# Layer 2: sums copied by ScalarE and gated by GpSimd, residual added on TensorE

### What is the reference?

```
tn  = layernorm(t) * ln_g + ln_b                  # t: windows of x, 64 tokens x 128 channels
xi, z = split(tn @ W_in + b_in)                   # 256 channels each
xc  = silu(causal_conv4(xi)); dbl = xc @ W_x      # -> dr, Bm, Cm
delta = softplus(dr @ dt_w + dt_b)
h   = exp(delta * A) * h + (delta * xc) * Bm      # scan over 64 tokens, 16 states a channel
y   = sum_states(h * Cm) + xc * D
y   = y * silu(z)                                 # the gate
out = y @ W_out + b_out + x                       # the residual
```

### What was edited?

VectorE's gate (read `y_acc` from PSUM, times `z_silu`) becomes two steps: ScalarE copies `y_acc` to `y_gated` in SBUF, in its unit 2 ahead of the SiLU work of the next chunk, and GpSimd multiplies it in place by `z_silu`, in its unit 1 ahead of that unit's product. VectorE's residual becomes one more matmul of the projection, of x through the identity, and ScalarE copies the result back to x in its unit 5.

```diff
-            def project_out():
+            def project_out(n):
                 nc.tensor.matmul(PF[:, 0, :], out_b[:], ones_row[:], start=True, stop=False)
+                nc.tensor.matmul(PF[:, 0, :], ident[:], windows(X[:, cols(n)]).rearrange("p h n w -> p n h w"), start=False, stop=False)
                 for h in range(DH):
                     m = nc.tensor.matmul(PF[:, 0, :], w_out[:, h, :], YG[:, h, :], start=False, stop=(h == DH - 1))
...
                         if back:
-                            pe.wait_ge(gated, gt.next())
+                            pe.wait_ge(y_copied, yc.next())
                         for h in range(DH):
                             nc.tensor.matmul(PY[:, h, :], skip[:, h, :], XC[:, q, h, :], start=True, stop=False)
...
                         if back:
-                            pe.wait_ge(zs_done, zs.value())
-                            project_out()
+                            if more:
+                                pe.wait_ge(zs_done, zs.value())
+                            pe.wait_ge(gated, gt.next())
+                            project_out(i - 1)
...
         def _(act):
+            def take_sums():
+                accd.n += UNITS
+                act.wait_ge(acc_mm, accd.value())
+                nc.scalar.copy(YG[:], PY[:]).then_inc(y_copied, 1)
+
+            def residual(n):
+                act.wait_ge(op_mm, opm.next())
+                nc.scalar.copy(windows(X[:, cols(n)]), by_window(PF[:, 0, :])).then_inc(added, 1)
...
                     elif more:
                         decays(1 - q, v + 2 - UNITS)
+                    if v == 2 and back:
+                        take_sums()
+                    if v == 5 and back:
+                        residual(i - 1)
                     if more:
                         front(1 - q, v, True, back)
...
         def _(dve):
-            def gate(q):
-                accd.n += UNITS
-                dve.wait_ge(acc_mm, accd.value())
-                nc.vector.tensor_tensor(YG[:], PY[:], ZS[:, q], ALU.mult).then_inc(gated, 1)
-
-            def residual(n):
-                dve.wait_ge(op_mm, opm.next())
-                xc = windows(X[:, cols(n)])
-                nc.vector.tensor_tensor(xc, xc, by_window(PF[:, 0, :]), ALU.add).then_inc(added, 1)
...
-                    if v == 1 and back:
-                        gate(1 - q)
-                    if v == 4 and back:
-                        residual(i - 1)
...
         def _(pool):
+            def gate(q):
+                pool.wait_ge(y_copied, yc.next())
+                nc.gpsimd.tensor_tensor(YG[:], YG[:], ZS[:, q], ALU.mult).then_inc(gated, 1)
+
             def chunk(i, q, back, more, more2):
                 for v in range(UNITS):
+                    if v == 1 and back:
+                        gate(1 - q)
                     pool.wait_ge(scanned, scn.next())
```

More of the change, by code:

```diff
@@ L890, in mamba @@
         hb_done, da_done, scanned, hc_done, acc_mm = (sem(n) for n in ("hb_done", "da_done", "scanned", "hc_done", "acc_mm"))
-        gated, op_mm, added = sem("gated"), sem("op_mm"), sem("added")
+        y_copied, gated, op_mm, added = sem("y_copied"), sem("gated"), sem("op_mm"), sem("added")
         block = ctx.enter_context(nc.Block())
@@ L923, in _ @@
             dpr, sq, nrm, ad, xc, zs, bcc = (Tally() for _ in range(7))
-            hcd, gt = Tally(RING), Tally()
+            hcd, gt, yc = Tally(RING), Tally(), Tally()
             pe.wait_ge(zeroed, ZEROED)
@@ L1009, in _ @@
                 lead(1, v, True)
-            chunk_ = [(dpr, 1), (sq, 1), (nrm, 1), (ad, 1), (xc, DH), (zs, DH), (bcc, 1), (hcd, UNITS), (gt, 1)]
+            chunk_ = [(dpr, 1), (sq, 1), (nrm, 1), (ad, 1), (xc, DH), (zs, DH), (bcc, 1), (hcd, UNITS), (gt, 1), (yc, 1)]
             chunks(pe, chunk, chunk_)
@@ L1014, in _ @@
             pe.wait_ge(gated, gt.next())
-            project_out()
+            project_out(NCH - 1)
         @block.scalar
@@ L1019, in _ @@
             cen, var, vln, cvm, zm, bcm, dpm, ab, ex, pls, dld, scf = (Tally() for _ in range(12))
-            dxd, hbd, lsd, gt = Tally(), Tally(), Tally(), Tally()
+            dxd, hbd, lsd, gt, accd, opm = Tally(), Tally(), Tally(), Tally(), Tally(RING), Tally()
             act.wait_ge(zeroed, ZEROED)
@@ L1104, in _ @@
             chunks(act, chunk, [(cen, 1), (var, 1), (vln, 1), (cvm, DH), (zm, DH), (bcm, 1), (dpm, 1), (ab, 1), (ex, 1), (pls, 1), (dld, 1),
-                                (scf, UNITS), (dxd, 1), (hbd, UNITS), (lsd, 1), (gt, 1)])
+                                (scf, UNITS), (dxd, 1), (hbd, UNITS), (lsd, 1), (gt, 1), (accd, UNITS), (opm, 1)])
+            take_sums()
+            residual(NCH - 1)
         @block.vector
@@ L1118, in _ @@
             bcl = [Tally() for _ in range(RING)]
-            hbd, da, scn, hcf, accd, opm = Tally(), Tally(), Tally(RING), Tally(), Tally(RING), Tally()
+            hbd, da, scn, hcf = Tally(), Tally(), Tally(RING), Tally()
             def normalise():
@@ L1153, in chunk @@
                     scn.n += 1
-                    if v == 1 and back:
-                        gate(1 - q)
-                    if v == 4 and back:
-                        residual(i - 1)
             normalise()
             normalise()
[L1161 to L1164, removed]
+            chunks(dve, chunk, [(rsd, 1), (dtx, 1), (hbd, UNITS), (da, UNITS), (scn, UNITS), (hcf, UNITS)] + [(t, 16 * GR // RING) for t in bcl])
         @block.gpsimd
         def _(pool):
-            scn, accf, lsd, lnd, rst, dld = Tally(RING), Tally(), Tally(), Tally(), Tally(), Tally()
+            scn, accf, lsd, lnd, rst, dld, yc = Tally(RING), Tally(), Tally(), Tally(), Tally(), Tally(), Tally()
             def softplus(v, q):
@@ L1195, in _ @@
                 softplus(v, 0)
-            chunks(pool, chunk, [(scn, UNITS), (accf, UNITS), (lsd, 1), (lnd, 1), (rst, 2), (dld, 1)])
+            chunks(pool, chunk, [(scn, UNITS), (accf, UNITS), (lsd, 1), (lnd, 1), (rst, 2), (dld, 1), (yc, 1)])
+            gate(1)
 ZEROED = 6 + RING
```

### What does the profiler show before the change?

How to read it: one execution, slowest core, us unless ns; L and a number is a source line. 1 busy time by engine, 2 the same in 40 slices (tenths; PEclk the granted TensorE clock), 3 DMA queues, 4 the chain that set the end, 5 groups by cost and what they waited for, 6 DMA issues and landing times. The chain is left out here.

```text
span 6406.9 us, 97757 instructions
## 1 busy us (share of the span) xinstructions
PE 5721.2 (89%) x24940; PEld 1841.9 (29%) x24940; DVE 5248.7 (82%) x6580; ACT 4329.3 (68%) x6867; POOL 4955.2 (77%) x3376
## 2 busy tenths in 40 slices
PE   5999999999999999999999999848888888888878
PEld 2222222222222222222222222213333333333335
DVE  7777777777777777777777777459999999999986
ACT  3777766777777677777777777546666666666633
POOL 2888887888888788888888888518778877877851
PEclk8999999999999999999999999969999999999989
DMA  1000000000000000000000000014444444444421
GB/s 57 0 1 1 0 1 1 1 1 0 1 1 0 1 1 0 1 1 1 1 0 1 1 0 1 8 50 141 144 143 141 141 143 145 144 140 145 143 79 53
DMA packets 80645, 293.46 MB, mean 46 GB/s; under 512 B 6741, under 2 KB 8704, under 8 KB 79872
## 3 DMA queue, kind: packets, MB, share of 16 engines
q1 hardware_dynamic: 78988, 289.68, 13.0%
q10 hardware_dynamic: 1396, 0.70, 0.0%
HBM read 279.87 MB, written 10.49 MB: 45 GB/s over the span
## 5 line engine op out<-in xcount | busy, mean ns | idle before, releaser
L370 POOL TENSOR_TENSOR prob_sums<-prob_sums,probs 128x512 f32<-128x512 f32 x2560 | 3254.9, 1271 | 532.9 <-ACT probs L508 355.9
L508 ACT ACTIVATE probs<-scores,qk_scale 128x512 f32<-128x512 f32 x4096 | 2494.1, 689 | 989.0 <-PE scores L569 960.7
L398 DVE TENSOR_REDUCE block_max<-ring 128x1 f32<-128x512 f32 x4096 | 2601.8, 685 | 621.5 <-PE ring L548 611.8
L548 PE MATMUL ring<-k_stack,q_stack 96*128 96x512 f16 x4096 | 1568.3, 389 | 124.6 <-DVE k_stack L409 81.7
L1190 POOL TENSOR_TENSOR l_state_c<-l_state,l_bc_rows 128x1024 f32<-128x1024 f32 x512 | 1203.3, 2359 | 401.6 <-DVE l_state L1152 391.8
L582 PE MATMUL out_acc<-probs,v_tiles 128*32 128x512 f32 x8192 | 1478.6, 606 | 37.9 <-POOL prob_sums L370 30.6
L569 PE MATMUL scores<-q_stack,k_stack 98*128 (+1 forms) x4096 | 1402.1, 383 | 42.9 <-DVE q_stack L419 22.3
L583 PE MATMUL out_acc<-probs,ones_sq 128*1 128x512 f32 x2560 | 1308.2, 592 | 0.0
L1152 DVE TENSOR_TENSOR_SCAN l_state<-l_decay,l_h_in 128x1024 f32<-128x1024 f32 x512 | 1170.2, 2285 | 16.6
L970 PE MATMUL l_y_acc<-l_state_c,l_ident 128*128 128x512 f32 x2048 | 1021.7, 634 | 179.2 <-POOL l_state_c L1190 179.1
L1082 ACT ACTIVATE l_decay<-l_delta,l_A 128x504 f32<-128x504 f32 x1024 | 669.8, 706 | 377.5 <-DVE l_state L1152 229.3
(11 more groups left out here) (220 smaller groups left out, 3945.7 us busy)
## 6 DMA issues: line engine op xcount, KB each, us to landing
l_bc_rows<-l_bc_dram SPq DMA_DIRECT2D x256, 1024.0 KB, 5.2
x_all<-in_x SPq DMA_DIRECT2D x4, 2048.0 KB, 14.9
out<-out_tile SPq DMA_DIRECT2D x32, 256.0 KB, 2.0
l_bc_dram<-l_bc_rank SPq DMA_DIRECT2D x32, 64.0 KB, 4.9
conv_wt<-in_l_wt SPq DMA_DIRECT2D x1, 576.0 KB, 4.3
conv_wr<-in_l_wr SPq DMA_DIRECT2D x1, 576.0 KB, 5.2
qk_w<-in_qk_w ACTq DMA_DIRECT2D x1, 256.0 KB
l_w_in<-in_l_w_in SPq DMA_DIRECT2D x1, 256.0 KB
```

The source lines that it names most:

```text
L370: nc.gpsimd.tensor_tensor(PA[:, q, :], src(0) if i == 0 else PA[:, q, :], src(e), ALU.add).then_inc(sum_done, 1)
L398: nc.vector.reduce_max(M8[:, n % DT, n // DT:n // DT + 1], bank, AX.X).then_inc(free, 1)
L508: nc.scalar.activation(P[:, j % NP, k, :], S[:, 2 * (j % 2) + k, :], ACT.Exp, scale=t.qk_scale[:, 1:2]).then_inc(exp_done, 1)
L548: m = nc.tensor.matmul(bank, QS[nh % 2][0:96, bass.ds(nc_ * CH + (n % DT) * 128, 128)], KS[nh % 2][0:96, (n // DT) * CH:(n // DT + 1) * CH ...
```

### How fast was the old version?

| | |
|---|---|
| time, median of 3 | 6411.29 us (6409.67 to 6411.52) |
| the profiled execution: time, span | 6408.69 us, 6406.9 us |
| busy, whole span: PE, DVE, ACT, POOL | 89%, 82%, 68%, 77% |
| one GpSimd product (L1190), same unit of three chunks, starts at | 4977.66, 5036.90, 5096.14 us |
| VectorE in 4500 to 5700 us: scans L1152, input products L1145 | 740.5 us, 398.7 us |
| the same stretch: normalisation L1123, residual L1133 | 13.7 us, 13.2 us (x20, mean 662 ns) |
| GpSimd in that stretch: products L1190 | 763.9 us, mean 2360 ns |
| mean granted TensorE clock, whole span | 0.965 |

### Did it help?

Change in run time: +0.70%.

| | before | changed |
|---|---|---|
| time, median of 6 | 6411.41 us (6409.67 to 6413.89) | 6457.77 us (6451.10 to 6459.87) |
| ratio to before | | 1.0070, 95% interval 1.0057 to 1.0083 |
| the profiled execution: time, span | 6408.69 us, 6406.9 us | 6459.69 us, 6457.9 us |
| busy, whole span: PE, DVE, ACT, POOL | 89%, 82%, 68%, 77% | 89%, 81%, 68%, 78% |

The change costs 46 us. The order of events is the one forecast, the size is not. Most of the loss lies in the chunks: from the start of VectorE's first scan to the end of its last, layer 2 took 1894.5 us before and 1937.5 us changed, 43.0 us more or 1.4 us for each of 31 chunks.

The account below looks back on a forecast made before the run. A second loop through GpSimd, TensorE and ScalarE, 59.6 us, was to replace VectorE's 59.24 us pace: 0.35 us a chunk, about 10 us over 31 chunks, plus about 3 us of tail, giving 6424 us, range 6380 to 6460.

Parts of the forecast that it names:

- The order of events: Layer 2: ScalarE's copy waits for the last sum, SiLUs start later, and VectorE waits for `delta_x`; a chunk grows 0.35 us.
- VectorE paces the kernel before, and would need 57.8 us without gate and residual: Layer 2 chunk of 59.24 us: losing gate (1.20 us) and residual (0.66 us) leaves VectorE about 57.8 us.
- 45 forecast: Layer 2: about 45 us given back over 31 chunks if nothing but VectorE bound.
- A second loop takes over, at 58.1 + 1.9 + 0.9 - 1.3 = 59.6 us: Layer 2 chunk, through GpSimd, TensorE and ScalarE: 58.1 us, plus 1.9 late SiLU load, 0.9 identity matmul, less 1.3 absorbed.
- The wait of 1.0 us that was to absorb part of this: ScalarE's L1054 began at 5034.50 although its matmul ended at 5033.54; this was to absorb about 1.0 us.
- The other 0.3 us of the 1.3 us absorbed: Further absorption of 0.3 us in the second loop, placed only "elsewhere".
- the length of that loop in the usual chunk: Layer 2's second loop: 59.6 us a chunk, growth 0.35 us, about 10 us over 31 chunks.
- GpSimd's gate fits in its idle time: GpSimd after unit 0: the gate, 2.36 us, fits in idle time and costs nothing there.
- The identity matmul costs 0.9 us in the loop: TensorE, ahead of the sums and projections that feed the softplus: the extra matmul adds 0.9 us, half of a pair's 1.98.
- A tail of 3 us for copy, slower gate and extra matmul behind the last chunk: After layer 2's chunks: copy, slower gate and extra matmul add about 3 us.
- The way to the other side: Unseen loop slack, a microsecond or two at waits for ScalarE, keeps VectorE's 57.8 us pace: near 6370 us; faster 0.26.

### Why was the prediction right in direction and missed in size?

**The main cause.** The changed kernel took 6457.8 us against 6411.4 us. The gate's first half, ScalarE's copy of the sums, stands ahead of the next chunk's SiLUs and waits there for the last sum of the chunk before. That lengthens a loop through all engines (GpSimd's last softplus product, its last state products, the last sum on TensorE, SiLUs, projections, softplus, and again) until it, and not VectorE, sets the length of a chunk; and it leaves TensorE idle for 3.56 us ahead of the z projection (the matmuls that make z), behind which its granted clock is low while it does that projection and the skip matmuls (xc times D), work that lies in the loop. A chunk went from 59.2 us to 59.4 us where the clock stayed full there, and to 61.0 to 61.9 us in the 25 of 30 where it did not. With useless matmuls put into the idle stretch and no wait of the loop moved, the clock there stayed at 1.00, a chunk took 59.44 us and the kernel 6418.1 us. So some 40 us of the 46 us are the clock. Most of the rest is the tail behind the last chunk, 3.7 us longer than before; the longer loop at full clock costs next to nothing, since from the first scan to the last layer 2 then takes 1894.5 us, as before.

**VectorE paces the kernel before, and would need 57.8 us without gate and residual: right.** With the copy put after the first SiLUs, or with the skip matmuls put before the z projection, VectorE paces again and a chunk takes 57.80 us; those kernels took 6371.9 and 6372.4 us. The chunks give back 44.8 us there, 45 forecast, and the tail takes some 5 us of it: the gain that the change was due is 39 to 40 us, and it was hidden by the loop.

**A second loop takes over, at 58.1 + 1.9 + 0.9 - 1.3 = 59.6 us: right for full clock.** The measured length there is 59.44 us. The start of the SiLU table load moved by 1.9 us, as said, and VectorE waits for `delta_x`, as said (3.26 us in a chunk of 61.13 us). The wait of 1.0 us that was to absorb part of this, ahead of ScalarE's first softplus step, is gone. The other 0.3 us of the 1.3 us absorbed was a guess that no row bore; the measured growth at full clock, from 58.1 to 59.44 us, leaves 0.6 us for it.

**The step that failed is the length of that loop in the usual chunk.** Its terms were read in one chunk, in which the z projection and the skip took 3.71 us. The prediction had no term for the clock. In 21 of 30 chunks of the kernel before they took 4.9 us or more, behind an idle stretch of 2.5 to 3.1 us, and the chunk on which the sum stood, 58.1 us long, was itself the shortest: the one ahead of it took 60.6 us. Before, the low clock was nearly free: VectorE was not kept waiting, and the z projections started 59.24 us apart whether slow or quick. Once the loop bound, the low clock was paid, 1.5 to 1.7 us in most chunks and 2.4 us in three: the chunks grew by 43 us, or 1.4 us each, where 11 us, or 0.35 us each, were forecast. The forecast of 6424 us was thus 34 us low. That the time still lies inside its range of 6380 to 6460 us, by 2 us, is luck, as no part of the range was reckoned from the clock.

The Trainium skill, "TensorE: Matmul & The Clock Gate", section "The HAM clock gate (the "warmup" mystery)", says that the array's clock is gated by how busy the engine has lately been and that activity releases it. The trace agrees: granted 0.72 behind an idle stretch of 3.56 us, 1.00 in the same place when the stretch is filled.

**GpSimd's gate fits in its idle time: right.** With half of the gate left out the kernel took 6460.7 us, no less than 6457.8 us, and in a chunk of the changed kernel GpSimd still idles 6.68 us later on, waiting for ScalarE. The whole gate was not left out in any run.

**The identity matmul costs 0.9 us in the loop: right as a term, harmless by itself.** It takes 0.96 us of TensorE's time in the changed kernel. With only the residual moved the kernel took 6398.0 us, 13 us less than before; ScalarE's SiLUs are not held back in it.

**A tail of 3 us for copy, slower gate and extra matmul behind the last chunk: right.** From the last sum of layer 2 to the first matmul of the next layer it took 9.46 us before and 13.17 us changed, 3.7 us more. With the idle stretch filled it took 14.72 us, and that difference of 5.3 us is nearly all of the 5.8 us by which that kernel is slower than before.

**The way to the other side, slack in the loop that keeps VectorE in front at about 6370 us,** did not come about by itself, but its time is the one that both reorderings (the copy put later, the skip matmuls put first) reached.

What stays open: with only the gate moved, the kernel took 6472.8 us, 15 us more than with both halves, though TensorE has 0.9 us less to do. Its z projection and skip took 6.2 to 6.6 us in all chunks but the first two, after the same idle 3.56 us. That the lower clock lasts longer there is shown; why it does is not.

### What carries over to other kernels?

When the busiest engine is relieved, add up the next loop through all engines, over many rounds and not one: a round shorter than its neighbours is a bad sample, and TensorE's share of it differed by 1.5 to 2.4 us with the clock here. A step moved to an engine with idle time brings its wait with it, and everything behind it in that engine's order waits too, so put it behind the work that others need. A low clock costs only where TensorE's work lies in the binding loop: in the same chunk one drop cost 1.5 us or more and another, behind a longer idle stretch, nothing. Independent matmuls belong into a wait of TensorE on the path: the skip products, moved there, gave 85 us against the changed kernel.

### What did the runs show of the hardware?

Useless matmuls made a kernel faster: 1.7 us of them in a chunk, in an idle stretch, took 40 us off. The same idle stretch of 3.56 us was followed by full clock in 5 of 29 chunks of the changed kernel, by 5.2 to 6.2 us for the z projection and skip in the other 24, and by about 6.6 us in most chunks with only the gate moved. After idle stretches of 1.8 to 1.9 us the clock was low in 3 of 26 chunks of the kernel with the copy put later, after 2.5 to 3.1 us in 21 of 29 chunks of the kernel before. What the clock does behind an idle stretch could not be read from its length alone.

The Trainium skill, "TensorE: Matmul & The Clock Gate", section "HAM oscillation — how this bites in real kernels", advises, for a loop of narrow matmuls that waits between its rounds, to restructure it so that the engine stays warm. The traces agree for a wait on ScalarE: with the skip products moved into the idle stretch the z projection took its 2.16 us of full clock in all chunks but the first.
